# Layer 1 attention: staged query and key rows stored three times in score order, by halves of tokens, and loaded 48 partitions at a time by groups of heads

## The edit

Each staged part is stored to the place or places at which the scores read it, so that `qk_mem` holds for each pair of heads and each of its two heads three stacked rows (r) of 16 features; a part that is used twice is stored twice. The stores go by halves of tokens, each as soon as its half is split. The loads then take all 48 partitions of a head at once, for two pairs of heads, and each group of heads has a semaphore of its own.

```diff
-        qk_mem = nc.dram_tensor("qk_mem", [B, 2, 2, P, 2, S], F32, kind="Internal").ap()
+        qk_mem = nc.dram_tensor("qk_mem", [B, 2, 2, HN // 2, 3, HD, S], F32, kind="Internal").ap()
...
-        qk_rows = [tally(f"qk_rows{n}") for n in range(2)]
+        qk_rows = [tally(f"qk_rows{n}") for n in range(NQ)]
...
             def staged_out(L, b, c, what):
-                stg_lo.wait(sp, (L, b, c, what, 1))
-                sp.dma_start(qk_mem[b, c, "qk".index(what)],
-                             STGR[:, "qk".index(what), :, :].bitcast(F32)).then_inc(stg_out[what].sem, 16)
-
-            def stacked_rows(L, b, c, what):
+
+                for h in range(2):
+                    stg_lo.wait(sp, (L, b, c, what, h))
+                    cols = slice(512 * h, 512 * h + 512)
+                    for r, n in ((0, 0), (1, 0), (2, 1)) if what == "q" else ((0, 0), (1, 1), (2, 0)):
+                        sp.dma_start(qk_mem[b, c, "qk".index(what), :, r, :, cols],
+                                     STG[what][n][:, cols].bitcast(F32)).then_inc(stg_out[what].sem, 16)
+
+            def stacked_rows(L, b, c, what, half):

                 stg_out[what].wait(sp, (L, b, c))
-                src = qk_mem[b, c, "qk".index(what)].rearrange("(p h d) n s -> h n d p s", p=4, h=2)
+                src = qk_mem[b, c, "qk".index(what)].rearrange("(a p h) r d s -> a h (r d) p s", a=2, h=2)
                 for h in range(2):
-                    dst = (Q if what == "q" else K[h])[STK * h:STK * h + 3 * HD, 4 * c:4 * c + 4, :].bitcast(F32)
-                    for r, n in ((0, 0), (1, 0), (2, 1)) if what == "q" else ((0, 0), (1, 1), (2, 0)):
-                        sp.dma_start(dst[HD * r:HD * r + HD], src[h, n]).then_inc(qk_rows[c].sem, 16)
+                    pairs = slice(4 * c + 2 * half, 4 * c + 2 * half + 2)
+                    sp.dma_start((Q if what == "q" else K[h])[STK * h:STK * h + 3 * HD, pairs, :].bitcast(F32),
+                                 src[half, h]).then_inc(qk_rows[2 * c + half].sem, 16)
...
-                    stacked_rows(1, b, c, "q")
-                    stacked_rows(1, b, c, "k")
+                    for half in range(2):
+                        stacked_rows(1, b, c, "q", half)
+                        stacked_rows(1, b, c, "k", half)
...
-                    if L == 1 and st[0] == "st" and st[2:] == (0, 0) and st[1] % 2 == 0:
-                        qk_rows[st[1] // 2].wait(pe, (L, b))
+                    if L == 1 and st[0] == "st" and st[2:] == (0, 0):
+                        qk_rows[st[1]].wait(pe, (L, b))
```

More of the change, by code:

```diff
@@ L439, in adaln_kernel @@
                     what.plan((L, b))
+                for g in range(NQ):
+                    qk_rows[g].plan((L, b), 16 * 4)
                 for c in range(2):
-                    qk_rows[c].plan((L, b), 16 * 12)
                     for what in "qk":
-                        stg_out[what].plan((L, b, c), 16)
+                        stg_out[what].plan((L, b, c), 16 * 6)
                 continue
```

## The program it belongs to

```python
q = _feature_map((hidden_states @ Wq.T).reshape(b, t, H, D), gamma, beta)
k = _feature_map((hidden_states @ Wk.T).reshape(b, t, H, D), gamma, beta)
v = (hidden_states @ Wv.T).reshape(b, t, H, D)
attn = jnp.einsum('bqhd,bkhd->bhqk', q * D ** (-0.5), k) ** 2
attn = jnp.where(mask, attn, 0.0)            # causal
o = jnp.einsum('bhqk,bkhd->bqhd', attn, v) / (jnp.sum(attn, axis=-1) + EPS)
```

## Baseline

| | us |
|---|---|
| median of 3 runs | 2181.28 (2180.31 to 2185.84) |
| the profiled execution's own time | 2178.64 |
| its span | 2177.0 |
| TensorE (PE) busy | 1844.5 (85%) |
| VectorE (DVE) busy | 1282.1 (59%) |
| ScalarE (ACT) busy | 628.2 (29%) |

### Its profile

How to read it: one execution, slowest core, us unless ns; L and a number is a source line. 1 busy time by engine, 2 the same in 40 slices (tenths; PEclk the granted TensorE clock), 3 DMA queues, 4 the chain that set the end, 5 groups by cost and what they waited for, 6 DMA issues and landing times. The chain is left out here.

```text
span 2177.0 us, 30416 instructions
## 1 busy us (share of the span) xinstructions
PE 1844.5 (85%) x9786; PEld 1360.9 (63%) x9786; DVE 1282.1 (59%) x3056; ACT 628.2 (29%) x1110; POOL 553.9 (25%) x831
## 2 busy tenths in 40 slices
PE   4788877888359999981698688699999999999998
PEld 3644465444349889970444344478878877887886
DVE  7776257663723333338355356777676667667677
ACT  2445532545322222225354364300010010001000
POOL 6212251223554636015033033311000101010100
PEclk8899988999579999995899899899999999999999
DMA  9100000001132422022830741000000000000001
GB/s 364 47 3 2 2 1 2 2 2 67 61 135 81 130 82 86 30 76 59 156 38 1 146 49 45 10 30 24 24 20 20 29 10 30 20 29 10 29 10 39
DMA packets 62357, 108.85 MB, mean 50 GB/s; under 512 B 7444, under 2 KB 41750, under 8 KB 61208
## 3 DMA queue, kind: packets, MB, share of 16 engines
q1 hardware_dynamic: 55992, 82.32, 14.5%
q0 software_dynamic: 6240, 24.91, 3.6%
HBM read 69.33 MB, written 37.88 MB: 49 GB/s over the span
## 5 line engine op out<-in xcount | busy, mean ns | idle before, releaser
L1722 DVE SCALAR_TENSOR_TENSOR AC<-PS,WP,AC 128x256 f32<-128x256 f32 x896 | 392.3, 479 | 201.3 <-PE PS L1789 195.7
L1789 PE MATMUL PS<-EH,XH 128*128 128x512 f32 x1024 | 410.0, 400 | 0.3
L1789 PE MATMUL PS<-EH,XL 128*128 128x512 f32 x1024 | 404.6, 395 | 0.0
L1789 PE MATMUL PS<-EL,XH 128*128 128x512 f32 x1024 | 404.4, 395 | 0.0
L1091 ACT ACTIVATE PR<-PS 128x1024 f32<-128x1024 f32 (+4 forms) x448 | 268.7, 655 | 280.9 <-PE PS L1959 225.5
L872 POOL TENSOR_SCALAR_AFFINE_SELECT PR<-PR 128x128 f32<-128x128 f32 x512 | 146.2, 292 | 486.0 <-ACT PR L1091 425.7
L1391 DVE TENSOR_REDUCE MP<-PS 128x1 f32<-128x512 f32 (+3 forms) x384 | 194.9, 551 | 93.0 <-PE PS L1835 69.5
L957 POOL TENSOR_TENSOR EL<-ER,EH 128x1024 fp32r<-128x1024 f32 x32 | 77.2, 2414 | 639.1 <-ACT EH L1187 639.1
L1789 PEld LDWEIGHTS PS<-EH,XH 128*128 128x128 f32 x1024 | 193.2, 189 | 45.5 <-DVE AC L1722 2.0
L1789 PEld LDWEIGHTS PS<-EH,XL 128*128 128x128 f32 x1024 | 193.1, 189 | 45.3
L1789 PEld LDWEIGHTS PS<-EL,XH 128*128 128x128 f32 x1024 | 193.3, 189 | 41.8
(11 more groups left out here) (313 smaller groups left out, 2829.8 us busy)
## 6 DMA issues: line engine op xcount, KB each, us to landing
slot_mem<-OT SPq DMA_DIRECT2D x68, 256.0 KB, 3.6
ER<-in_ew SPq DMA_DIRECT2D x64, 256.0 KB, 2.8
R<-in_w POOLq DMA_DIRECT2D x12, 896.0 KB, 5.0
qk_mem<-STGR SPq DMA_DIRECT2D x8, 1024.0 KB, 15.6
Q<-qk_mem SPq DMA_DIRECT2D x24, 256.0 KB, 10.4
RW<-in_w POOLq DMA_DIRECT2D x6, 896.0 KB, 5.7
XT<-slot_mem SPq DMA_DIRECT2D x39, 128.0 KB, 2.1
slot_mem<-YO SPq DMA_DIRECT2D x39, 128.0 KB, 1.7
```

The lines of the kernel that those rows point to most:

```text
L1722: dve.scalar_tensor_tensor(out=acc, in0=PS[:, 2 + t % 4, e * D:(e + 1) * D], scalar=weights[:, t, e:e + 1], in1=acc, op0=ALU.mult, op1=ALU ...
L1789: ins = pe.matmul(out_, a, w, start=first and n == 0, stop=last and n == len(pairs) - 1, skip_group_check=True)
```

## A guess before measuring

The prediction took the DMA engines, whose stores release ScalarE's first squared score, as the bound. Block 1's stores ending at 1087 us, 5 us later than 1081.9, gave 2181 plus 10 over two batches: 2191 us, range 2156 to 2214.

## Measured

Change in run time: +0.75%.

| | before | after |
|---|---|---|
| median | 2180.80 us (6 runs, 2178.41 to 2185.84) | 2197.25 us (6 runs, 2196.18 to 2199.49) |
| ratio, 95% interval | | 1.0075 (1.0062 to 1.0088) |
| profiled execution, its span | 2178.64, 2177.0 us | 2196.42, 2194.8 us |

A forecast was written before the change was run, and what follows sets the result against it.

The forecast's parts named there:

- the DMA queue ahead of ScalarE's release: Before ScalarE's first squared score: the queued stores and loads set when it starts, 1081.9 us before the change.
- Half rate of the stores: Stores to 8 blocks of 16 rows: if dealt over 8 engines only, 172 GB/s, half of 344.
- Rate of the loads: Loads writing 48 partitions: estimated at 200 GB/s, 3.1 MB in 16 us, where 123 GB/s gives 26.
- The sum: Batch 0 from 1039 us: block 0's stores to 1057, its loads to 1069, block 1's stores to 1087, 5 us later.
- the 18 us for a block's stores: Each block's stores ahead of ScalarE's release: 3.1 MB at 172 GB/s take 18 us, where 2.1 MB took 6.
- The other side: Stores keep 16 engines at 344 GB/s: 9 us a block, release 9 us earlier a batch, near 2160 us; faster 0.32.

## Review

### Why the prediction was right on the direction and short on the size

**Main cause.** Each new store names 8 blocks of 16 rows as its destination, and the DMA engines were then busy for 0.52 of the time at about 200 GB/s, against 0.98 at 416 for the stores before. These stores stand ahead of ScalarE's first squared score, which overwrites their source, so the time that they take is paid in both batches. Two runs carry this: the change with its rows laid out so that each store has 128 evenly spaced rows took 2171.5 us, below the kernel before with 2179.5 (ratio 0.9961), and the kernel before with only its store destination broken into 8 blocks took 2196.6 us (ratio 1.0067).

**What bounds the stretch.** The prediction took the DMA queue ahead of ScalarE's release as the bound. The runs bear this out: ScalarE's first squared score of batch 1 moved by 16.3 us, of the 17.8 between the two profiled executions, while TensorE's own wait for loads (19.1 us before) vanished and brought nothing: its wait for ScalarE's squared scores rose from 9.3 to 30.3 us.

**Half rate of the stores.** The prediction put the stores at 172 GB/s, half of 344, if each was dealt over 8 engines only. Measured were 200 to 203 while they ran alone. That is half all the same, but of 416: the stretch from which the 344 was read has loads in its last part. In the packet records of the traces, a packet of such a store took as long as before, but half as many were under way at once. A packet of 2 KB took a median of 84 ns in the changed kernel and with even rows alike, with 8 to 9 under way in the one and 16 to 17 in the other; a packet of 8 KB took 309 ns in the kernel before and in its variant with stores in blocks, with 16 and 8 under way. So the engines did not become slower; half of them had no part in these stores. The Trainium skill (DMA: Bandwidth & Descriptors, "Why a DMA increments its semaphore by 16 and not by 1") says that a transfer is dealt over the largest number of engines up to 16 that divides the slowest dimension of both sides, here 8. By that rule half of the engines stand idle, and the trace agrees: the engines' busy share was 0.50 to 0.53 in the stretches of such stores alone, and 1.03 with 128 even rows.

**Rate of the loads.** Forecast 200 GB/s for 48 partitions; alone they ran at 195 in block 0 and at 174 in block 1. With the loads cut back to 16 partitions and a third of the size the changed kernel stood 23.8 us over before instead of 16.5, so the wide loads gave back 6 to 7 us.

**The sum: the step that missed.** The prediction gave 18 us to block 0's stores, 12 to the rest of its loads and 18 to block 1's stores, which released ScalarE at 1087 us, 5 us later than before in each batch, 10 together. Measured in batch 0 were 20.3, about 13 and about 17, and a release at 1089.3: block 0's stores took from their first issue at 1038.84 us to 1059.2, and block 1's stores took over from the loads near 1072.5, where the DMA share falls from 1.01 (1071 to 1072 us) to 0.59 (1073 to 1074 us). The term that failed is the 18 us for a block's stores, bytes divided by one rate, and it failed in two ways that partly cancelled. The rate was too low: at the measured 201 GB/s the 3.1 MB would have taken 15.6 us. But the stores did not run at that rate from issue to release: nothing moved in the first 1.3 us, the last packet ended 0.5 us before the release, and from 1041 to 1046 us the rate was 159 GB/s. That the total missed by only 6 us is in part luck. In all the longer chain cost 7.1 us in batch 0, after taking off 0.3 us by which the whole stage began later, and 8.9 us in batch 1, where the three parts took about 19.7, 14 and 19 us; why the last one was longer there stays open. So the time was 2197 us and not 2191.

**The other side.** With all 16 engines on the stores the prediction put the time near 2160 us. The run with even rows, which is that case, took 2171.5 us: the store rate was no lower than forecast (362 GB/s), but every part took longer than forecast. Block 0's stores took 12.8 us from issue to release in batch 0 and 10.7 in batch 1, not 9, and block 0's loads ran at 159 GB/s and not at 200. So the gain was 7.9 us and not 20. In all: the added stores, the halves, the groups and the wide loads together are worth -7.9 us; the block addressing costs 17.1 us on the stores of before and 24.4 us (7.9 plus 16.5) on those of the change, 1.43 times as much for 1.5 times the bytes.

### What to carry to other kernels

Before a layout in DRAM is changed to make loads wide, look at what it does to the outermost dimension of the stores' destination: here 8 blocks of 16 rows in place of 128 even rows halved their rate, and a reordering inside the stacked axis that both operands share kept the stores and the loads whole. A DMA share near one half while transfers wait in the queue is the sign to look for. A wait taken from one engine is worth nothing while another engine on the same path waits for a later transfer: TensorE's 19.1 us of waiting for loads went, and ScalarE's wait for the stores set the end.

### What the runs showed of the hardware that had not been expected

The rate of loads into few partitions depends on more than their width, with the DMA engines fully busy in all cases: 16 partitions in 256 KB transfers gave 125 GB/s, 16 partitions in 128 KB transfers 146, and 48 partitions in 384 KB transfers 174 to 184 for block 1. For block 0 they had 195 in the changed kernel, but with even rows only 159 at the same width and size. What sets these differences was not tried.
